# Ring of eighteen gather places, and attention scores handled by pairs of groups

**Profile.** How to read it: one execution, slowest core, us unless ns; L and a number is a source line. 1 busy time by engine, 2 the same in 40 slices (tenths; PEclk the granted TensorE clock), 3 DMA queues, 4 the chain that set the end, 5 groups by cost and what they waited for, 6 DMA issues and landing times.

```text
span 11608.5 us, 231644 instructions
## 1 busy us (share of the span) xinstructions
PE 9005.2 (78%) x69511; PEld 8248.7 (71%) x69512; DVE 5033.5 (43%) x16207; ACT 1106.7 (10%) x4214; POOL 7232.5 (62%) x7201
## 2 busy tenths in 40 slices
PE   6777777765888898897788778876887679777976
PEld 5555555554887788897688668866786679666966
DVE  8766665655444444103552245224522362227322
ACT  0011111110234530000000000000000000000000
POOL 0477777776777667000367766775677567756776
PEclk6555555557999999998655555555555555555555
DMA  1233333332334431665632244223422262217222
GB/s 63 59 71 72 70 71 71 71 68 68 98 128 150 163 108 50 220 235 195 228 112 54 54 157 131 53 54 115 164 52 53 72 204 52 52 41 237 54 53 54
DMA packets 516694, 1183.28 MB, mean 102 GB/s; under 512 B 166552, under 2 KB 290723, under 8 KB 498578
## 3 DMA queue, kind: packets, MB, share of 16 engines
q1 hardware_dynamic: 281062, 797.91, 21.5%
q0 software_dynamic: 230240, 370.38, 12.5%
q10 hardware_dynamic: 5056, 10.16, 0.3%
HBM read 1026.39 MB, written 151.53 MB: 101 GB/s over the span
## 4 chain that ended last, share of the span: by engine, by line
POOL 37%; PE 26%; issue 17%; DMA 9%; DVE 7%; DVEq 2%; ACT 1%; POOLq 0%; ACTq 0%; SPq 0%
POOL AGG L775 7%; PE ps L985 6%; POOL row_ring L775 6%; POOL X L775 5%; PE ps L936 5%; POOL REC L775 4%; POOL H L775 4%; DMA rec_dst<-rec_ring,pos_ring 4%; POOL rec_b L750 4%; POOL rec_dst L750 3%; PE ps L964 3%; DMA TB<-lo_d 2%; PE ps L962 2%; DMA TA<-lo_d 2%; PE ps L934 2%
## 5 line engine op out<-in xcount | busy, mean ns | idle before, releaser
L934 PEld LDWEIGHTS ps<-ones_f,dw_ring 128*128 128x128 f32 x8320 | 2249.9, 330 | 934.9 <-issue 934.8
L1352 DVE TENSOR_SCALAR dw_ring<-col_f,t_lo,t_alpha 128x128 f32<-128x128 f32 x4160 | 1124.9, 367 | 3284.1 <-PE ps L936 3281.7
L934 PE MATMUL ps<-ones_f,dw_ring 128*128 128x1 f32 x8320 | 1811.7, 287 | 844.2 <-DMA X<-table,idx_ring 162.7
L775 POOL DMA_INDIRECT row_ring<-table,idx_ring x528 | 515.9, 977 | 1483.4 <-DMA table<-TA 1168.4
L750 POOL DMA_INDIRECT rec_b<-rec_ring,pos_ring x800 | 837.0, 1046 | 567.4 <-DVE pos_ring L1280 323.9
L855 PE MATMUL ps<-row_ring,dw_ring 125*128 125x150 f32 x1600 | 681.5, 529 | 627.1 <-ACT bkt_seen L632 614.7
L775 POOL DMA_INDIRECT H<-table,idx_ring x768 | 752.6, 980 | 474.5 <-issue 232.2
L750 POOL DMA_INDIRECT rec_dst<-rec_ring,pos_ring x800 | 856.9, 1071 | 298.7 <-issue 270.9
L775 POOL DMA_INDIRECT X<-table,idx_ring x792 | 780.2, 985 | 241.3 <-issue 241.0
L775 POOL DMA_INDIRECT AGG<-table,idx_ring x792 | 775.1, 979 | 241.3 <-issue 240.7
L1009 PE MATMUL ps<-hs_parts,dw_ring 128*128 128x25 bf16 x12480 | 704.9, 182 | 282.7 <-DVE dw_ring L1735 200.1
(11 more groups left out here) (434 smaller groups left out, 18873.9 us busy)
## 6 DMA issues: line engine op xcount, KB each, us to landing
REC<-adj SPq DMA_DIRECT2D x125, 1600.0 KB, 6.3
TB<-lo_d SPq DMA_DIRECT2D x265, 512.0 KB
TA<-lo_d SPq DMA_DIRECT2D x260, 512.0 KB
adj<-REC SPq DMA_DIRECT2D x125, 960.0 KB
TA<-rows_f SPq DMA_DIRECT2D x200, 500.0 KB
TA<-rows_h SPq DMA_DIRECT2D x200, 250.0 KB
rec_b<-rec_ring,pos_ring POOLq DMA_INDIRECT x800
rec_dst<-rec_ring,pos_ring POOLq DMA_INDIRECT x800
```

The lines of the kernel that those rows point to most:

```text
L775: pool.indirect_dma_start(rows_in[place][:, j, :], None, tab, bass.IndirectOffsetOnAxis(ap=idx_ring[:, place, j:j + 1], axis=0)).then_inc( ...
L934: nc.tensor.matmul(psf[:, bass.ds(blocks[j] + W_SUM, 1)], dw_ring[:, u % 2, j, :], ones_f[:, 0:1], start=False, stop=False, skip_group_che ...
L1352: last = V.tensor_scalar(dw_ring[:, u % 2, j, :], col_f[:, 0:P], t_lo[:, tl], t_alpha[:, tl], ALU.is_equal, ALU.mult)
```

**Timings so far.**

| what | value |
|---|---|
| median of 3 runs | 11594.82 us (11593.74 to 11610.57) |
| profiled execution, its time | 11610.58 us |
| profiled execution, its span | 11608.5 us |
| first scores matmul loads to the end: the five attention layers | from about 5,676 us on |
| GpSimd busy, whole span | 7232.5 us (62%) |
| TensorE busy, whole span | 9005.2 us (78%) |
| VectorE busy, whole span | 5033.5 us (43%) |

**Computes.**

```python
def _gat_layer(x, src, dst, ea, W, We, a_src, a_dst, a_edge, b, n):
    h = x @ W
    e = ea @ We
    s = (h @ a_src)[src] + (h @ a_dst)[dst] + e @ a_edge
    s = jax.nn.leaky_relu(s, NEG_SLOPE_ATT)
    smax = jax.ops.segment_max(s, dst, num_segments=n)
    ex = jnp.exp(s - jax.lax.stop_gradient(smax)[dst])
    denom = jax.ops.segment_sum(ex, dst, num_segments=n)
    alpha = ex / denom[dst]
    out = jax.ops.segment_sum(h[src] * alpha[:, None], dst, num_segments=n)
    return out + b
...
x0 = _gat_layer(x, src, dst, ea, Ws[0], ...)
h = x0
for i in range(MID):                      # MID = 3
    c = _gat_layer(h, src, dst, ea, Ws[i + 1], ...)
    h = (1.0 - ALPHA) * c + ALPHA * x0
    h = (1.0 - beta) * h + beta * (h @ mid_ws[i])
    h = jax.nn.leaky_relu(h, 0.01)
return _gat_layer(h, src, dst, ea, Ws[L - 1], ...)
```

**Patch.** The ring of gathered rows has 18 places in place of 16. The two new ones lie in the upper part of `TA` and in the weights `a_src` and `a_dst`, which are no longer needed by then and are put side by side for it. With 104 groups and 18 places, five turns of the loop and 14 single groups follow each other, where there were six turns and 8.

In the scores, VectorE now makes the one-hot of group u+2 as soon as TensorE has finished group u (ahead of that group's own picking), and does the second one-hot, the product and the sum once for two groups, on 400 elements for each partition in place of 200. Two groups share one PSUM bank (32 columns for each tile). One more group of digits is loaded for each layer. The second one-hot of VectorE is bf16 in place of float32.

```diff
-RR = 16
+RR = 18
...
-        a_src = sb("a_src", [P, NL, D])
-        a_dst = sb("a_dst", [P, NL, D])
+        a_both = sb("a_both", [P, 2, NL, D])
+        a_src, a_dst = a_both[:, 0], a_both[:, 1]
...
+                   + three_places(recf, ring_at) + [t[:, at:at + GT * D].rearrange("p (j d) -> p j d", d=D) for t, at in (
+                       (words_t, 0), (col_f, P), (flat(TA), 2 * GT * P), (a_both[:].rearrange("p q l d -> p (q l d)"), 0))])
...
-        oh_hi = flat(TB)[:, 0:2 * GT * NB].rearrange("p (h t c) -> p h t c", h=2, c=NB)
-        pr_hi = flat(TB)[:, 512:512 + 2 * GT * NB].rearrange("p (h t c) -> p h t c", h=2, c=NB)
+        oh_hi = xt_ring[:, 0, 0:2 * GT * NB].bitcast(BF16).rearrange("p (h t c) -> p h t c", h=2, c=NB)
+        pr_hi = flat(TB)[:, 0:4 * GT * NB].rearrange("p (h t c) -> p h t c", h=2, c=NB)
...
         def tiles_bank(t):
-            return psf[:, t * 1024:(t + 1) * 1024].rearrange("p (j c) -> p j c", c=P)
+            return ps[:, t, :].rearrange("p (j c) -> p j c", c=32)
...
-                with pe.Fori(0, SG // 2) as i:
-                    for h in range(2):
-                        pe.wait_ge(oht_ready, i * 2 + (l * (SG + 1) + h + 3))
-                        pe.wait_ge(score_read, i * 2 + (l * SG + h + 1))
-                        pe.wait_ge(hd_staged, i * 2 + (l * SG + h + 1))
-                        pg = tiles_bank(h)
+                with pe.Fori(0, SG // 4) as i:
+                    for u in range(4):
+                        h = u % 2
+                        pe.wait_ge(oht_ready, i * 4 + (l * (SG + 2) + u + 3))
+                        if h == 0:
+                            pe.wait_ge(score_read, i * 2 + (l * (SG // 2) + u // 2 + 1))
+                        pe.wait_ge(hd_staged, i * 4 + (l * SG + u + 1))
+                        pg = tiles_bank(u // 2)[:, h * GT:(h + 1) * GT]
...
                 with v.Fori(0, SG // UN) as i:
                     for u in range(UN):
-                        h = u % 2
-                        v.wait_ge(score_mm, i * UN + (n0 + u + 2))
-                        turn(u + 1, i).then_inc(oht_ready, 1)
-                        source_blocks(1 - h, i * (UN * GT) + (u + 1) * GT)
                         v.wait_ge(score_mm, i * UN + (n0 + u + 3))
-                        V.tensor_tensor(pr_hi[:, h], tiles_bank(h)[:, :, 0:NB], oh_hi[:, h],
+                        turn(u + 2, i).then_inc(oht_ready, 1)
+                        if u % 2 == 0:
+                            continue
+                        q = u // 2 % 2
+                        source_blocks(1 - q, i * (UN * GT) + (u + 1) * GT)
+                        V.tensor_tensor(pr_hi[:, q], tiles_bank(q)[:, :, 0:NB], oh_hi[:, q],
                                         ALU.mult).then_inc(score_read, 1)
                         v.drain()
-                        V.tensor_reduce(t_alpha[:, bass.ds(i * (UN * GT) + u * GT, GT)], pr_hi[:, h], AX_X, ALU.add)
+                        V.tensor_reduce(t_alpha[:, bass.ds(i * (UN * GT) + (u - 1) * GT, 2 * GT)], pr_hi[:, q], AX_X, ALU.add)
```

More of the change, by code:

```diff
@@ L234, in build @@
         t_c = sb("t_c", [P, NL, NT_D])
-        t_hi = sb("t_hi", [P, NT_D + GT], BF16)
+        t_hi = sb("t_hi", [P, NT_D + 2 * GT], BF16)
         t_alpha = sb("t_alpha", [P, NT_A])
@@ L335, in build @@
         rows_in = ([row_ring[:, 0], row_ring[:, 1]] + three_places(flat(AGG)) + three_places(flat(X)) + three_places(flat(H))
-                   + three_places(recf, ring_at) + [t[:, at:at + GT * D].rearrange("p (j d) -> p j d", d=D) for t, at in ((words_t, 0), (col_f, P))])
-        assert len(rows_in) == RR and 3 * GT <= NB and P + GT * D <= NTB
+                   + three_places(recf, ring_at) + [t[:, at:at + GT * D].rearrange("p (j d) -> p j d", d=D) for t, at in (
+                       (words_t, 0), (col_f, P), (flat(TA), 2 * GT * P), (a_both[:].rearrange("p q l d -> p (q l d)"), 0))])
+        assert len(rows_in) == RR and 3 * GT <= NB and P + GT * D <= NTB and 2 * GT * P + GT * D <= NB * D and GT <= 2 * NL
         lo_ring = [t[:, o:o + GT * P].bitcast(BF16) for t, o in
@@ L342, in build @@
         oht_ring = oht_flat.rearrange("p h (t s c) -> p h t s c", t=GT, s=2)
-        oh_hi = flat(TB)[:, 0:2 * GT * NB].rearrange("p (h t c) -> p h t c", h=2, c=NB)
-        pr_hi = flat(TB)[:, 512:512 + 2 * GT * NB].rearrange("p (h t c) -> p h t c", h=2, c=NB)
-        assert 2 * GT * NB <= 512 and 1024 + 2 * GT * P <= NB * D and 2 * GT <= NB
+        oh_hi = xt_ring[:, 0, 0:2 * GT * NB].bitcast(BF16).rearrange("p (h t c) -> p h t c", h=2, c=NB)
+        pr_hi = flat(TB)[:, 0:4 * GT * NB].rearrange("p (h t c) -> p h t c", h=2, c=NB)
+        assert 4 * GT * NB <= 1024 and 1024 + 2 * GT * P <= NB * D and SG % 4 == 0
         def tiles_bank(t):
-            return psf[:, t * 1024:(t + 1) * 1024].rearrange("p (j c) -> p j c", c=P)
+            return ps[:, t, :].rearrange("p (j c) -> p j c", c=32)
         iotas = sem("iotas")
@@ L567, in _ @@
                 store_table(l, TA)
-                first = l * (SG + 1)
+                first = l * (SG + 2)
                 def lo_group(g, place):
@@ L581, in _ @@
                 lo_group(SG, 0)
+                sp.wait_ge(oht_ready, first + SG)
+                lo_group(SG + 1, 1)
                 if l == 0:
@@ L1452, in _ @@
             V.tensor_copy(lo_i, recd[:, :, D_SRC])
-            V.memset(t_hi[:, NT_D:NT_D + GT], 0.0)
+            V.memset(t_hi[:, NT_D:NT_D + 2 * GT], 0.0)
             v.drain()
@@ L1732, in turn, with source_blocks @@
                     place = u % LR
-                    before_l = l * (SG // LR + (place == 0))
+                    before_l = l * (SG // LR + (place < 2))
                     v.wait_ge(lo_landed[place], i * (16 * UN // LR) + 16 * (before_l + u // LR + 1))
                     return V.tensor_scalar(oht_flat[:, u % 2], lo_ring[place], pid_f[:], None, ALU.is_equal)
-                def source_blocks(h, first):
-                    V.tensor_tensor(oh_hi[:, h], bc(block_b[:].unsqueeze(1), [P, GT, NB]),
-                                    bc(t_hi[:, bass.ds(first, GT)].unsqueeze(2), [P, GT, NB]), ALU.is_equal)
+                def source_blocks(q, first):
+                    V.tensor_tensor(oh_hi[:, q], bc(block_b[:].unsqueeze(1), [P, 2 * GT, NB]),
+                                    bc(t_hi[:, bass.ds(first, 2 * GT)].unsqueeze(2), [P, 2 * GT, NB]), ALU.is_equal)
                 v.wait_ge(score_mm, n0 + 1)
                 turn(0, 0).then_inc(oht_ready, 1)
+                v.wait_ge(score_mm, n0 + 2)
+                turn(1, 0).then_inc(oht_ready, 1)
                 source_blocks(0, 0)
```

**After the run.** The kernel now needs 0.96% less time.

The changed kernel takes 11487.68 us (median of 4 runs, 11467.84 to 11499.9) beside 11594.28 us for the kernel before: a ratio of 0.9904, 95% interval [0.9887, 0.9921], so about 107 us less. Its profiled execution took 11467.84 us, with a span of 11465.8 us. It was the fastest of its four, and the profiled execution of the kernel before was the slowest of its own, so the two profiles lie 143 us apart: 118 us of it in the five layers, and 25 us ahead of the first one's scores, in work that the change does not act on.

A forecast was written before the change was run, and what follows sets the result against it. GpSimd's gathers were taken to set the end of a layer, with nearly full DMA engines limiting the scores' gain: 11594.8 - 100 (two places) - 17 (shorter scores) = 11478 us, between 11390 and 11520.

The forecast's parts named there:

- 100 us from the two added ring places: Aggregation, five layers: two more places move two groups into GpSimd's standstill, ending each layer 20 us earlier, 100 us in all.
- 17 us from shorter scores: Scores, five layers: the shorter VectorE work was given 3 to 4 us a layer, 17 us in all.
- the reason given: Scores: the DMA engines are already 91% busy at 310 GB/s, and the bytes stay or grow.
- The prediction's 65 MB at 310 to 330 GB/s: Scores of a layer: loads and gathers of about 65 MB at that rate again take close to 200 us.
- VectorE's possible gain: Scores: VectorE's operations go from 1.85 us to about 1.65 us a group, which would take some 20 us off.
- One step: GpSimd's standstill: two added groups at 11.8 us each need 23.7 of its 48 us, so they fit.
- The other side: Scores: with DMA engines full, added gathers and loads stretch them over 20 us a layer, ending at about 11625 us; slower 0.03.

**Why the prediction was right.**

The forecast was 11478 us, 117 us less, made of 100 us from the two added ring places and 17 us from shorter scores. Measured were 107 us less by the medians, a ratio of 0.9904 with the interval [0.9887, 0.9921]. In the profiled executions the stretch from the first layer's scores to the end went from 5938.7 to 5820.8 us, 118 us less.

- **The main cause: two gathered groups a layer moved out of the stretch where GpSimd sets the pace.** GpSimd issues one gather each 1.25 us there, 10.0 us for a group of eight, so two groups fewer should end a layer 20 us earlier. The aggregation went from 902.1 to 882.0 us in the mean of five layers, 20.0 us each. With the eighteen places alone, and the scores as they were, it took 882.8 us and the kernel 96 us less (ratio 0.9917 [0.9901, 0.9934]). With the new scores and sixteen places it stayed at 902.4 us. The two places are nearly the whole gain, by the mechanism that was forecast.
- **The scores gained 4 us a layer, as forecast, and for the reason given.** The stretch shrank by 3.9 us (235.2 to 231.3), and with the new scores and sixteen places by 4.5 us, 21 us in all (ratio 0.9982 [0.9972, 0.9992]). The reason was that the DMA engines were nearly full. In the second layer VectorE's busy time and its waits ahead of the sums fell by 17.9 us together, but its waits for digits grew by 17.7 us. With the digits' bytes halved the same changed scores took 206.2 us, 25.1 us less, while VectorE's busy time in the second layer was nearly unchanged (165 us, with all the bytes 167).
- **The small size of that gain was a judgement.** The prediction's 65 MB at 310 to 330 GB/s come to 197 to 210 us, which leaves room for anything from nothing to 13 us a layer. That 3 to 4 us came out so closely is partly luck.
- **VectorE's possible gain was right by its size and not by its terms.** The forecast of some 20 us added up the durations of four operations a group. These overlap: in the second layer all of VectorE's operations add up to 200 us, in 176 us of busy time. So the busy time fell by only 8.8 us. The other half, 9.1 us, came from the waits ahead of the sums, which the forecast did not count. Where the loads had room, the pairs were worth 18.5 us a layer (224.7 to 206.2 us with half the bytes in both kernels).
- **DMA was not all that held the scores before.** The old scores with half the bytes gained 10.5 us a layer; the rest was VectorE's chain of four operations a group, with VectorE busy for 173 of 199 us. The pairs shortened that chain and uncovered the loads behind it: four places are loaded, and each is turned into one-hots and loaded again, so that the groups cannot come faster than the loads.
- **One step was off, and did not count.** The two added groups were to take 23.7 us of the 48 us that GpSimd stood still, at 11.8 us each, which with the shorter scores would have left some 20 us. In the second layer 41.9 us were left, because each gather beside the new scores took 1.34 us in place of 1.48. Gathers that are sooner done ahead of a standstill only make it longer: in the kernel with the new scores and sixteen places it grew from 52 to about 65 us a layer, and the aggregation stayed at 902.4 us. What counts is how many groups wait in the ring when TensorE begins, and when it begins.
- **The other side did not come.** The fear was that the added gathers and the added load of digits, on full DMA engines, would stretch the scores by over 20 us a layer. With eighteen places and the old scores they grew by 0.6 us, and in the changed kernel, which has the added load too, they were 3.9 us shorter.

The Trainium skill, page "DMA: Bandwidth & Descriptors", section "Where 436 GB/s comes from", puts the limit of loads from HBM at about 358 GB/s a core. The trace does not show that limit at work: with loads and gathers together the changed kernel moved 333 GB/s in the mean from 6,805 to 6,990 us, its DMA engines busy for 0.96 of the time, but up to 381 GB/s in single slices of 4.6 us. The kernel before moved 323 GB/s from 6,855 to 7,040 us. No run here tells what sets the rate of the engines.

**What to carry to other kernels.**

Where a producer is held by a full ring and then sets the pace for a whole stage, each added place is worth one item at the producer's undisturbed pace, once a stage, as long as the standstill lasts; how fast the ring was filled does not matter. Before shortening an engine's chain, look at what comes next in line: here the shorter chain saved 18.5 us a layer where the loads had room, and 4 us where they had not. A run with half the bytes and the same work shows at once which of the two it is.

**What the runs showed of the hardware that was not expected.**

The gathers' pace goes by VectorE's instructions and not by the DMA engines' load. In the aggregation a gather keeps GpSimd busy for about 0.94 us; beside the scores its mean was 150.59 / 128 = 1.18 us before and 149.09 / 144 = 1.04 us in the changed kernel. With the digits halved, when the DMA engines had time free, it was 158.54 / 126 = 1.26 us beside the old scores, longer than with full loads, and 139.59 / 139 = 1.00 us beside the new ones.

The trace shows where the slow gathers lie. These are rows of the kernel before, GpSimd's and VectorE's in order of time:

```profile
6870.26 1.44 POOL L775 DMA_INDIRECT H<-table,idx_ring  x1 [0.30 <-issue]
...
6871.09 0.36 DVE L1752 TENSOR_TENSOR TB<-ps,TB 128x200 f32<-128x200 f32 x1
...
6872.01 1.45 POOL L775 DMA_INDIRECT H<-table,idx_ring  x1 [0.30 <-issue]
...
6872.84 0.36 DVE L1752 TENSOR_TENSOR TB<-ps,TB 128x200 f32<-128x200 f32 x1
...
6873.76 1.01 POOL L775 DMA_INDIRECT H<-table,idx_ring  x1 [0.30 <-issue]
6873.90 0.75 DVE L1735 TENSOR_SCALAR dw_ring<-TB,pid_f 128x2048 bf16<-128x2048 bf16 x1 [0.16 <-DMA TB<-lo_d]
```

In the second layer's scores of the kernel before, VectorE's product with the second one-hot (L1752) was running 0.9 us after the start of 54 of the 128 gathers. 53 of those took over 1.3 us, and of the other 74 gathers one did. Such a gather and its pause take 1.75 us, as long as VectorE takes for a group there, so the next gather meets the product again, until a wait of VectorE (here 0.16 us for digits) breaks the step. With half the digits VectorE waits less, and 78 of 128 gathers met the product, all of them slow: this is why their mean rose. In the changed kernel the new product ran at that moment in 22 of 144 gathers, and only one of these took over 1.3 us (of all 144, ten). The new product works on 400 elements, with a bf16 one-hot from another tile; which of these makes the difference was not tried.

The Trainium skill, page "SBUF — State Buffer", section "SBUF: two separate sides", says that VectorE and GpSimd share a pair of ports, that a VectorE instruction in a two-port mode, or one with two inputs in SBUF against a GpSimd operation that reads SBUF, holds it for its whole length while GpSimd waits, and that GpSimd's writing of descriptors can be held up by the first kind. The gathers of 1.44 us look like a wait for VectorE, but the product at whose time they fall reads one of its two inputs from PSUM, and no run here isolates what holds them.
